# Transformer layer on eight cores: the last pair's input rows loaded ahead of w1, bias rows spread one by one, engine orders written anew

## Chip, cores and metric

One Trainium2 chip, 8 cores (two dies of four). Each core runs the same program on 8 of 64 graphs and holds all weights; no core talks to another. The metric is the device time in microseconds of the slowest core, lower is better.

## What is computed

One pre-norm transformer layer for graphs of 128 tokens with 256 channels, 8 heads of 32, and an MLP of 1024, all in float32:

```
nx  = layernorm(x, g1, b1)
q, k, v = nx @ Wq + bq, nx @ Wk + bk, nx @ Wv + bv      # 8 heads
s   = where(adj, q k^T / sqrt(32), -1e9)                # adj: 128 x 128 per graph
x   = x + softmax(s) v @ Wo + bo
x   = x + gelu(layernorm(x, g2, b2) @ W1 + b1) @ W2 + b2
```

## The kernel before

A core's 8 graphs are worked on in 4 pairs (256 tokens). Tokens lie on the 128 partitions for LayerNorm and softmax and on the free axis for the projections. A product that must keep float32 accuracy is three matmuls of rounded halves (hi by hi, lo by hi, hi by lo), so every weight and every normalised input is first split in an upper and a lower half; ScalarE and VectorE make the upper halves, GpSimd and VectorE the lower ones.

Each engine has its own hand-written list of steps, and counting semaphores tie them together; nothing else orders the work. A step waits at the head of its engine's list, and all behind it wait too. The stages of a pair i (graphs 2i and 2i+1) are:

- SP (L247 to L262) loads: first rows, column constants, the three bias rows (L250), wq, masks, rows of pair 1, wv, masks, rows of pair 2, wo, w1, rows of pair 3, w2. ScalarE's queue loads graph 1 and wk.
- VectorE: `pair_stats`, `variances`; GpSimd `inv_std` (L287, L290); VectorE `pair_norm` (L605).
- TensorE `transposed` (L906); ScalarE `transposed_out` (L425), VectorE `upper_half` (L613), GpSimd `lower_half` (L298).
- TensorE `keys`, `queries`, `values` (L880, L916, L922); ScalarE `keys_out` (L443) and `queries_out` (L449), VectorE `values_out` (L638).
- TensorE `scores` (L972), 32 matmuls for a pair; VectorE `scores_out` (L650) adds the mask and takes the minimum; ScalarE `exps` (L456); VectorE `reciprocals`; GpSimd `normalise` (L315).
- TensorE `weights_transposed(g, k)` (L986), four heads at a time into one PSUM bank. ScalarE's `weights_out` (L464) copies the first four heads out, and only then may the second four go in; VectorE's `weights_out` (L664) copies those.
- TensorE `weighted_values` (L999), `out_projection` (L1009); then the second LayerNorm, `transposed_2` (L1023), `n2_out` on ScalarE (L475), `up` (L1051) and `down` (L1070) with `gelu` on ScalarE.

Two things are done once at the start. `warm_up` (L885) runs matmuls of the identity that nobody reads: ten before the first rows are in, one behind that wait, and two behind the spreads (`WARM`, L40). `spread_biases` (L887) spreads the bias rows bv, bo and b2 over the partitions: matmuls with a single row of ones, bv and bo in one of 512 columns into bank 2 (L890), b2 in one of 256 columns into bank 3 (L892). It waits for all three rows. ScalarE's `bias_rows_out` copies them out (L412, L414), and `rows_done` counts the copies; the first `scores` wait for both, since they write banks 2 to 5.

The first pair's keys and first query half run in this order on TensorE:

```python
pe.wait_ge(x_in[0], 16)
warm_up(WARM[1])
transposed(0)
spread_biases()
warm_up(WARM[2])
project_upper(K, k_ps(0, 0), 0, 0)
```

Of the kernel before, what the change touches and what calls it, by code (L numbers as in the profile page):

```python
# [8 lines left out]
ACT = mybir.ActivationFunctionType  # L9
# [7 lines left out]
def build_gnn_layer(nc, x, adj, columns, wq, wk, wv, bv, wo, bo, w1, w2, b2, out):  # L17
# [22 lines left out]
    WARM = (10, 1, 2)  # L40
# [3 lines left out]
    with ctx:  # L44
# [3 lines left out]
        def sem(name):  # L48
            return ctx.enter_context(nc.semaphore(name))
# [120 lines left out]
        bias_in = sem("bias_in")  # L170
# [66 lines left out]
        def _(sp):  # L237
# [11 lines left out]
            for n, row in enumerate((bv, bo, b2)):  # L249
                sp.dma_start(bias_one[:, n, :], row.partition_broadcast(1)).then_inc(bias_in, 16)  # L250
# [6 lines left out]
            load_wide(wo_sb[:, :, :], wo, wo_in)  # L257
            sp.dma_start(mlp_raw[:, 0, :].rearrange("p (k c) -> p k c", k=KT),
                         w1.rearrange("(k p) n -> p k n", p=P)).then_inc(mlp_in[0], 16)
            load_pair(3)  # L260
# [14 lines left out]
        def _(pool):  # L275
# [43 lines left out]
            def add_out_bias(i):  # L319
                pool.wait_ge(rows_done, 1)  # L320
# [21 lines left out]
            def add_mlp_bias(i):  # L342
                pool.wait_ge(rows_done, 2)
# [11 lines left out]
            weights_lo(V, slice(0, 2))  # L355
            masks(1)
            lower_half(1)
            add_out_bias(0)
            inv_std(2)
            normalise(0, 0)  # L360
            masks(2)
            normalise(0, 1)
            normalise(1, 0)
            lower_half(2)
            normalise(1, 1)
            inv_std(3)
# [4 lines left out]
            mlp_lower(2)  # L371
            lower_half(3)
            normalise(3, 0)
            normalise(3, 1)
            normalise(4, 0)
            inv_std2(0)
            mlp_lower(3)
            normalise(4, 1)
            masks(3)
            add_out_bias(1)  # L380
            normalise(5, 0)
# [6 lines left out]
            add_mlp_bias(1)  # L388
            normalise(7, 0)
            add_out_bias(3)  # L390
            normalise(7, 1)
            inv_std2(2)
            add_mlp_bias(2)
            mlp_lower(4)
            mlp_lower(5)
            mlp_lower(6)
            mlp_lower(7)
            inv_std2(3)
# [3 lines left out]
        def _(act):  # L402
# [6 lines left out]
            def bias_rows_out(n):  # L409
                act.wait_ge(rows_mm, n + 1)  # L410
                if n == 0:
                    nc.scalar.activation(bias_rows[:, 0:2, :], halves_of(2), ACT.Copy).then_inc(rows_done, 1)  # L412
                else:
                    nc.scalar.activation(bias_rows[:, 2, :], bank[3][:, 0:H], ACT.Copy).then_inc(rows_done, 1)  # L414
# [82 lines left out]
            first_upper()  # L497
            weights_hi(Q)
            bias_rows_out(0)
            bias_rows_out(1)  # L500
            first_transposed_out()
            keys_out(0, [0])
            weights_hi(V)
            keys_out(0, [1])
# [6 lines left out]
            queries_out(1)  # L511
            weights_out(0)
            transposed_out(2)
            exps(1, 4, 8)
            weights_out(1)
            exps(2, 0, 7)
            keys_out(2)
            queries_out(2)
            exps(2, 7, 8)
            weights_out(2)  # L520
# [3 lines left out]
            exps(3, 1, 3)  # L524
            exps(3, 3, 8)
            exps(4, 0, 6)
            weights_out(3)
            keys_out(3)
            exps(4, 6, 8)
            exps(5, 0, 3)  # L530
            queries_out(3)
            exps(5, 3, 4)
            weights_out(4)
            exps(5, 4, 5)
            heads_out(1)
# [50 lines left out]
        def _(dve):  # L586
# [150 lines left out]
            first_lower(0)  # L737
# [486 lines left out]
```

## Time and profile before

| | us |
|---|---|
| median of 3 runs (lowest, highest) | 106.80 (106.47, 106.81) |
| the profiled execution | 106.55 |
| its span on the slowest core (core 5) | 104.8 |
| spans of the eight cores | 103.5 to 104.8 |
| busy on core 5: TensorE / VectorE / ScalarE / GpSimd | 99.2 / 76.3 / 74.7 / 53.4 |

The span runs from the first to the last instruction of a core; what lies around it is part of the execution's time. PE is TensorE, PEld its weight loads, DVE VectorE, ACT ScalarE, POOL GpSimd, SP the queue of loads and stores. In a timeline each row has the start in us from the span's start, the duration in us, the engine, the line, what is written and read, and the count; in square brackets stands the idle time ahead of it and what ended that. Matmuls are pipelined, so the distance from start to start says what one costs, and the duration more than that. A granted clock of 1.0 is TensorE at 2.4 GHz, 0.5 at 1.2 GHz.

### The profile page before, as it was taken

The numbers are of one execution on the slowest core, as the hardware profiler recorded it, in microseconds if no ns is written. First come the engines' busy times: TensorE is split into PE (matmuls) and PEld (weight loads), VectorE is DVE, ScalarE is ACT, GpSimd is POOL, SyncE is SP. The second block draws the span as 40 slices with busy tenths as digits, with TensorE's granted clock in tenths as the row PEclk, the third lists the DMA queues.
The fourth block names the chain that finished last, engine by engine and source line by source line (L and its number), as shares of the span: only waits on it lengthen the run. The fifth ranks groups of instructions, "written<-read, shape, count | busy, mean of one in ns | idle before, by whom it ended". The sixth has DMA issues, their size and how long they took to land.

```text
span 104.8 us, 2790 instructions; the slowest of 8 cores (103.5 to 104.8 us)
## 1 busy us (share of the span) xinstructions
PE 99.2 (95%) x942; PEld 93.7 (89%) x942; DVE 76.3 (73%) x287; ACT 74.7 (71%) x243; POOL 53.4 (51%) x66
## 2 busy tenths in 40 slices
PE   4989999799999999999999999999999999999990
PEld 4947989798988999899899997999999999999990
DVE  0378469989999989999899897998455865302551
ACT  3337449999999997994599935919899859307900
POOL 3125369969969999939784969396200000000000
PEclk9995799999999999999999999999999999999999
DMA  2699998000000000000000000000000202000023
GB/s 56 203 236 270 287 321 283 11 3 0 0 6 0 0 6 3 0 0 9 0 3 0 0 0 6 0 6 0 3 0 0 100 22 85 0 0 0 0 87 119
DMA packets 5060, 5.57 MB, mean 53 GB/s; under 512 B 563, under 2 KB 4790, under 8 KB 5046
## 3 DMA queue, kind: packets, MB, share of 16 engines
q1 hardware_dynamic: 4630, 5.00, 15.8%
q10 hardware_dynamic: 416, 0.39, 1.1%
q8 instruction: 8, 0.13, 0.5%
q14 instruction: 6, 0.05, 0.2%
HBM read 4.34 MB, written 1.05 MB: 51 GB/s over the span
## 4 chain that ended last, share of the span: by engine, by line
PE 75%; POOL 10%; ACT 4%; DMA 3%; DVE 2%; issue 2%; POOLq 0%; DVEq 0%
PE bank L1070 22%; PE bank L1051 22%; PE bank L1009 7%; PE bank L986 6%; PE bank L916 4%; POOL pw L315 3%; PE bank L880 3%; DMA xs<-in_x 3%; POOL nt_lo L298 2%; PE bank L972 2%; POOL rstd L290 2%; PE bank L999 2%; PE bank L1023 2%; ACT nt_sb L425 2%; PE bank L922 2%
## 5 line engine op out<-in xcount | busy, mean ns | idle before, releaser
L456 ACT ACTIVATE pw<-pw,min_z 128x128 f32<-128x128 f32 x64 | 24.9, 398 | 2.7 <-DVE min_z L650 2.7
L721 DVE TENSOR_TENSOR h_lo<-h_sb,h_hi 128x256 fp32r<-128x256 f32 x32 | 15.1, 479 | 12.9 <-ACT h_sb L493 12.9
L315 POOL TENSOR_TENSOR pw<-pw,rinv 128x512 f32<-128x512 f32 x16 | 16.7, 1049 | 4.3 <-DVE rinv L658 4.0
L1070 PE MATMUL bank<-mlp_hi,h_hi 128*128 128x256 f32 x64 | 18.4, 288 | 0.2 <-ACT n_sb L475 0.2
L1051 PE MATMUL bank<-n_hi,mlp_hi 128*128 128x256 f32 x64 | 18.6, 291 | 0.0
L1051 PE MATMUL bank<-n_lo,mlp_hi 128*128 128x256 f32 x64 | 18.1, 283 | 0.0
L1070 PE MATMUL bank<-mlp_lo,h_hi 128*128 128x256 f32 x64 | 18.1, 283 | 0.0
L1051 PE MATMUL bank<-n_hi,mlp_lo 128*128 128x256 f32 x64 | 18.1, 283 | 0.0
L1070 PE MATMUL bank<-mlp_hi,h_lo 128*128 128x256 f32 x64 | 18.1, 283 | 0.0
L650 DVE CUSTOM_DVE_ANT_0 pw<-bank,mask_add 128x128 f32<-128x128 f32 x64 | 14.4, 282 | 0.0
L1070 PEld LDWEIGHTS bank<-mlp_hi,h_hi 128*128 128x128 f32 x64 | 12.3, 192 | 0.5 <-DVE h_lo L721 0.4
L456 ACT ACTIVATION_READ_ACCUMULATOR pw<-pw,min_z 128x1 f32 x64 | 12.6, 196 | 0.0
L1051 PEld LDWEIGHTS bank<-n_hi,mlp_hi 128*128 128x128 f32 x64 | 12.3, 192 | 0.1
L1070 PEld LDWEIGHTS bank<-mlp_lo,h_hi 128*128 128x128 f32 x64 | 12.3, 192 | 0.0
L1051 PEld LDWEIGHTS bank<-n_hi,mlp_lo 128*128 128x128 f32 x64 | 12.3, 192 | 0.0
L1070 PEld LDWEIGHTS bank<-mlp_hi,h_lo 128*128 128x128 f32 x64 | 12.3, 192 | 0.0
L1051 PEld LDWEIGHTS bank<-n_lo,mlp_hi 128*128 128x128 f32 x64 | 12.3, 192 | 0.0
L329 POOL TENSOR_TENSOR mlp_lo<-mlp_raw,mlp_hi 128x512 fp32r<-128x512 f32 x8 | 10.7, 1348 | 2.7 <-DVE mlp_hi L680 2.7
L489 ACT ACTIVATE h_hi<-bank,cols 128x256 fp32r<-128x256 f32 x16 | 7.7, 483 | 5.0 <-PE bank L1051 4.9
L986 PE MATMUL bank<-ident,pw 128*128 128x128 f32 x64 | 9.8, 276 | 0.8 <-POOL pw L315 0.6
L916 PE MATMUL bank<-nt_hi,wqkv_hi 128*128 128x256 f32 x32 | 9.5, 318 | 0.0
L493 ACT ACTIVATE h_sb<-bank,cols 128x256 f32<-128x256 f32 x16 | 7.8, 485 | 1.7 <-DVE h_lo L721 1.7
(88 smaller groups left out, 238.4 us busy)
## 6 DMA issues: line engine op xcount, KB each, us to landing
mlp_raw<-in_w SPq DMA_DIRECT2D x2, 1024.0 KB, 10.3
xs<-in_x SPq DMA_DIRECT2D x3, 256.0 KB, 6.6
out<-xs SPq DMA_DIRECT2D x3, 256.0 KB, 2.2
qkv_raw<-in_wk ACTq DMA_DIRECT2D x1, 256.0 KB, 3.7
qkv_raw<-in_wq SPq DMA_DIRECT2D x1, 256.0 KB, 5.2
qkv_raw<-in_wv SPq DMA_DIRECT2D x1, 256.0 KB, 5.3
wo_sb<-in_wo SPq DMA_DIRECT2D x1, 256.0 KB, 7.3
out<-xs SPq DMA_DIRECT2D x2, 128.0 KB, 1.7
```

Source lines behind the costliest of these rows:

```text
L315: nc.gpsimd.tensor_tensor(pw[:, u, hs, :], pw[:, u, hs, :], rinv[:, u, hs].unsqueeze(2).to_broadcast([P, HPT, S]), ALU.mult).then_inc(p_do ...
L329: nc.gpsimd.tensor_tensor(mlp_lo[:, n, part], mlp_raw[:, n, part], mlp_hi[:, n, part].bitcast(FP32), ALU.subtract)\
L456: nc.scalar.activation(pw[:, u, h, :], pw[:, u, h, :], ACT.Exp, bias=min_z[:, u, h:h + 1], scale=-1.0, accum_out=sums[:, u, h:h + 1]).then ...
L489: nc.scalar.activation(h_hi[:, n % HB, :], sums_of, ACT.Gelu, bias=b1_cols[:, f:f + 1]).then_inc(h_hi_done, 1)
L493: nc.scalar.activation(h_sb[:, n % 2, :], sums_of, ACT.Gelu, bias=b1_cols[:, f:f + 1]).then_inc(gelu_done, 1)
L650: nc.vector.tensor_tensor_reduce(out=pw[:, u, h, :], in0=s_ps[j][:, g % 2, k, :], in1=mask_add[:, g, :], scale=-SCALE, scalar=3e38, op0=AL ...
L721: nc.vector.tensor_tensor(h_lo[:, n % HB, :], h_sb[:, n % 2, :], h_hi[:, n % HB, :].bitcast(FP32), ALU.subtract).then_inc(h_lo_done, 1)
L916: nc.tensor.matmul(dst, w[:, n, k, m * P:(m + 1) * P], nt_hi[:, i % 2, k, :], start=(k == 0 and w is wqkv_hi), stop=False)
L986: mm = nc.tensor.transpose(pt_ps[:, h, :], pw[:, g % NB, HPT * k + h, :], ident[:, :])
L1009: mm = nc.tensor.matmul(wo_ps[:, b, :], oT[:, b, k, :], wo_sb[:, k, :], start=(k == 0), stop=(k == KT - 1))
L1051: mm = nc.tensor.matmul(up_ps(i, f), a[:, k, outs], b[:, i % 2, k, :], start=(n == 0), stop=(n == len(terms) - 1))
L1070: mm = nc.tensor.matmul(y_ps(i, j), a[:, n % HB, toks], b[:, f, :], start=(f == 0 and u == 0), stop=(f == FT - 1 and u == 2))
```

## The change

Rows of pair 3 are loaded ahead of w1. Each bias row has its own semaphore and its own matmul of 256 columns, in bank 2, 3 and 2 again; the third waits until row 0 has been copied out and stands between the two halves of pair 0's queries. The warm-up behind the first rows' wait is gone; behind the first two spreads there are three instead of two. `bias_rows_out` copies one row a time, behind the key copies. The lists of GpSimd, ScalarE, VectorE and TensorE are reordered, as shown; left out are the lists' later parts, where the same kind of reordering goes on (on VectorE up to the third pair's MLP), and single context lines.

```diff
@@ -37,7 +37,7 @@
-WARM = (10, 1, 2)
+WARM = (10, 3)
@@ -145,6 +145,9 @@
+def rows_ps(n):
+    return bank[2 + n % 2][:, 0:H]
@@ -167,7 +170,7 @@
-bias_in = sem("bias_in")
+bias_in = [sem("bv_in"), sem("bo_in"), sem("b2_in")]
@@ -247,7 +250,7 @@
-    sp.dma_start(bias_one[:, n, :], row.partition_broadcast(1)).then_inc(bias_in, 16)
+    sp.dma_start(bias_one[:, n, :], row.partition_broadcast(1)).then_inc(bias_in[n], 16)
@@ -255,9 +258,9 @@
 sp.dma_start(adj_u8[:, 2:G, :], adj[:, 2:G, :]).then_inc(adj_in, 16)
 load_pair(2)
 load_wide(wo_sb[:, :, :], wo, wo_in)
+load_pair(3)
 sp.dma_start(mlp_raw[:, 0, :].rearrange("p (k c) -> p k c", k=KT),
              w1.rearrange("(k p) n -> p k n", p=P)).then_inc(mlp_in[0], 16)
-load_pair(3)
 sp.dma_start(mlp_raw[:, 1, :].rearrange("p (f c) -> p f c", f=FT),
              w2.rearrange("(f p) n -> p f n", p=P)).then_inc(mlp_in[1], 16)
 
@@ -317,7 +320,7 @@
-    pool.wait_ge(rows_done, 1)
+    pool.wait_ge(rows_done, 2)
@@ -340,7 +343,7 @@
-    pool.wait_ge(rows_done, 2)
+    pool.wait_ge(rows_done, 3)
@@ -353,49 +356,49 @@
 masks(0)
 inv_std(1)
 weights_lo(V, slice(0, 2))
+inv_std(2)
+lower_half(1)
 masks(1)
-lower_half(1)
 add_out_bias(0)
-inv_std(2)
+inv_std(3)
 normalise(0, 0)
+normalise(0, 1)
+lower_half(2)
+normalise(1, 0)
+normalise(1, 1)
 masks(2)
-normalise(0, 1)
-normalise(1, 0)
-lower_half(2)
-normalise(1, 1)
-inv_std(3)
 mlp_lower(0)
 normalise(2, 0)
 mlp_lower(1)
 normalise(2, 1)
-mlp_lower(2)
...
 inv_std2(1)
 normalise(6, 0)
 normalise(6, 1)
-add_mlp_bias(1)
+add_out_bias(3)
 normalise(7, 0)
-add_out_bias(3)
 normalise(7, 1)
 inv_std2(2)
-add_mlp_bias(2)
-mlp_lower(4)
 mlp_lower(5)
 mlp_lower(6)
+inv_std2(3)
 mlp_lower(7)
-inv_std2(3)
+add_mlp_bias(0)
+add_mlp_bias(1)
+add_mlp_bias(2)
 add_mlp_bias(3)
 
 @block.scalar
@@ -408,10 +411,7 @@
 
 def bias_rows_out(n):
     act.wait_ge(rows_mm, n + 1)
-    if n == 0:
-        nc.scalar.activation(bias_rows[:, 0:2, :], halves_of(2), ACT.Copy).then_inc(rows_done, 1)
-    else:
-        nc.scalar.activation(bias_rows[:, 2, :], bank[3][:, 0:H], ACT.Copy).then_inc(rows_done, 1)
+    nc.scalar.activation(bias_rows[:, n, :], rows_ps(n), ACT.Copy).then_inc(rows_done, 1)
 
 def weights_hi(n):
     act.wait_ge(qkv_in[n], 16)
@@ -495,13 +495,14 @@
 
 weights_hi(K)
 first_upper()
+first_transposed_out()
 weights_hi(Q)
+keys_out(0, [0])
+keys_out(0, [1])
 bias_rows_out(0)
 bias_rows_out(1)
-first_transposed_out()
-keys_out(0, [0])
+bias_rows_out(2)
 weights_hi(V)
-keys_out(0, [1])
 transposed_out(1)
 exps(0, 0, 1)
 exps(0, 1, 8)
@@ -509,57 +510,57 @@
 exps(1, 0, 2)
 exps(1, 2, 4)
 queries_out(1)
+transposed_out(2)
 weights_out(0)
-transposed_out(2)
 exps(1, 4, 8)
+exps(2, 0, 7)
 weights_out(1)
-exps(2, 0, 7)
+queries_out(2)
 keys_out(2)
-queries_out(2)
 exps(2, 7, 8)
-weights_out(2)
 transposed_out(3)
 exps(3, 0, 1)
 heads_out(0)
 exps(3, 1, 3)
...
 exps(7, 7, 8)
+weights_out(7)
 nc.scalar.activation(early[:, 1:2], ident[:, 0:1], ACT.Gelu)
 gelu(0, 0)
 gelu(0, 1)
-weights_out(7)
+gelu(0, 2)
+heads_out(3)
 n2_out(2)
-heads_out(3)
-gelu(0, 2)
 gelu(0, 3)
...
@@ -735,58 +736,59 @@
 weights_lo(K, 1)
 first_halves()
 first_lower(0)
+first_lower(1)
+weights_lo(Q, 0)
 pair_stats(1)
 variances(1)
-first_lower(1)
-weights_lo(Q, 0)
+first_query_out(0)
 pair_norm(1)
-first_query_out(0)
 first_query_out(1)
+pair_stats(2)
+variances(2)
 upper_half(1)
 scores_out(0, 0)
-pair_stats(2)
 scores_out(0, 1)
-variances(2)
+pair_stats(3)
+variances(3)
+scores_out(1, 0)
+pair_norm(2)
+values_out(0)
 reciprocals(0, 0)
-values_out(0)
-scores_out(1, 0)
+mlp_upper(0)
 reciprocals(0, 1)
-pair_norm(2)
+scores_out(1, 1)
+mlp_upper(1)
+values_out(1)
+upper_half(2)
+scores_out(2, 0)
 reciprocals(1, 0)
-scores_out(1, 1)
-pair_stats(3)
-upper_half(2)
 weights_out(0)
-values_out(1)
 reciprocals(1, 1)
-variances(3)
-scores_out(2, 0)
-mlp_upper(0)
 scores_out(2, 1)
+pair_norm(3)
+scores_out(3, 0)
+reciprocals(2, 0)
 weights_out(1)
-reciprocals(2, 0)
-scores_out(3, 0)
-pair_norm(3)
-mlp_upper(1)
+scores_out(3, 1)
+reciprocals(2, 1)
 mlp_upper(2)
-reciprocals(2, 1)
-scores_out(3, 1)
 upper_half(3)
+scores_out(4, 0)
+reciprocals(3, 0)
 values_out(2)
-reciprocals(3, 0)
-scores_out(4, 0)
 weights_out(2)
 scores_out(4, 1)
 reciprocals(3, 1)
...
@@ -884,12 +885,12 @@
     for _ in range(times):
         nc.tensor.matmul(warm_ps, ident[:, :], ident[:, :], start=True, stop=True)
 
-def spread_biases():
+def spread_bias(n):
     pe.wait_ge(ones_done, 1)
-    pe.wait_ge(bias_in, 48)
-    nc.tensor.matmul(bank[2][:, :], ones_one[:, :], bias_one[:, 0:2, :], start=True, stop=True)\
-        .then_inc(rows_mm, 1)
-    nc.tensor.matmul(bank[3][:, 0:H], ones_one[:, :], bias_one[:, 2, :], start=True, stop=True)\
+    pe.wait_ge(bias_in[n], 16)
+    if n > 1:
+        pe.wait_ge(rows_done, n - 1)
+    nc.tensor.matmul(rows_ps(n), ones_one[:, :], bias_one[:, n, :], start=True, stop=True)\
         .then_inc(rows_mm, 1)
 
 def transposed(i):
@@ -961,7 +962,7 @@
     if i > 0:
         pe.wait_ge(z_done, 2 * HEADS * i)
     else:
-        pe.wait_ge(rows_done, 2)
+        pe.wait_ge(rows_done, 3)
     for k in ks:
         pe.wait_ge(k_out, KT * i + k + 1)
         pe.wait_ge(q_out, KT * i + k + 1)
@@ -1077,16 +1078,17 @@
 pe.wait_ge(consts, 1)
 warm_up(WARM[0])
 pe.wait_ge(x_in[0], 16)
+transposed(0)
+spread_bias(0)
+spread_bias(1)
 warm_up(WARM[1])
-transposed(0)
-spread_biases()
-warm_up(WARM[2])
 project_upper(K, k_ps(0, 0), 0, 0)
 project_upper(K, k_ps(0, 1), 0, 1)
 project_lower(K, k_ps(0, 0), 0, 0)
 project_lower(K, k_ps(0, 1), 0, 1)
 project_upper(Q, q_ps(0, 0), 0, 0)
 project_lower(Q, q_ps(0, 0), 0, 0)
+spread_bias(2)
 project_upper(Q, q_ps(0, 1), 0, 1)
 project_lower(Q, q_ps(0, 1), 0, 1)
 transposed(1)
@@ -1095,24 +1097,24 @@
 values(0)
 second_keys()
 queries(1)
-weights_transposed(0, 0)
 transposed(2)
 values(1)
+weights_transposed(0, 0)
+scores(1)
 weights_transposed(0, 1)
-scores(1)
+keys(2)
 weights_transposed(1, 0)
-keys(2)
+queries(2)
 weights_transposed(1, 1)
-queries(2)
+transposed(3)
 weighted_values(0)
+scores(2)
 weights_transposed(2, 0)
-transposed(3)
 values(2)
-scores(2)
 weights_transposed(2, 1)
 out_projection(0)
+weights_transposed(3, 0)
 keys(3)
-weights_transposed(3, 0)
 queries(3)
 weights_transposed(3, 1)
 values(3)
@@ -1134,15 +1136,15 @@
 weights_transposed(6, 1)
 out_projection(2)
 up(1, 0)
+weights_transposed(7, 0)
 up(1, 1)
-weights_transposed(7, 0)
+weights_transposed(7, 1)
 up(1, 2)
-weights_transposed(7, 1)
+weighted_values(3)
 up(1, 3)
 transposed_2(2)
-weighted_values(3)
+out_projection(3)
 down(0, 0)
-out_projection(3)
 down(0, 1)
 down(0, 2)
 up(2, 0)
```

## Rows read from the trace of the kernel before

**Rows 1.** Waits of TensorE on core 5: total us, times, longest.

```profile
PE bank L986 <- POOL pw L315: 0.6, 1, 0.6
PE bank L906 <- DVE nx L605: 0.5, 1, 0.5
PE bank L1070 <- ACT n_sb L475: 0.2, 1, 0.2
```

**Rows 2.** All cores: span and mean granted TensorE clock.

```profile
core 2: 104.7 us, clock 0.983
...
core 5: 104.8 us, clock 0.984
core 6: 104.4 us, clock 1.000
```

**Rows 3.** Windows, core 5: PE, PEld, DVE, ACT, POOL busy; PEclk, DMA share, GB/s.

```profile
8.50:9.00 0.50, 0.50 (x3) 0.42 (x3) 0.29 (x2) 0.50 (x2) 0.26 (x1) 0.50 1.11 238
...
11.50:12.00 0.50, 0.50 (x6) 0.50 (x5) 0.50 (x2) 0.08 (x1) 0.00 (x0) 0.81 1.10 260
```

**Rows 4.** Timeline of TensorE, core 5, 6 to 14 us.

```profile
6.97 1.12 PE L890 MATMUL bank<-bias_one,ones_one 1*128 1x512 f32 x2
...
8.58 1.22 PE L885 MATMUL bank<-ident 128*128 128x128 f32 x4
9.45 0.56 PE L916 MATMUL bank<-nt_hi,wqkv_hi 128*128 128x256 f32 x1
...
10.24 0.41 PE L916 MATMUL bank<-nt_hi,wqkv_lo 128*128 128x256 f32 x1
10.45 0.41 PE L916 MATMUL bank<-nt_hi,wqkv_hi 128*128 128x256 f32 x1
...
11.95 0.28 PE L916 MATMUL bank<-nt_hi,wqkv_hi 128*128 128x256 f32 x1
...
13.39 0.60 PE L906 MATMUL bank<-ident,nx 128*128 128x128 f32 x4
```

**Rows 5.** Timeline of TensorE, core 6, 8 to 12 us.

```profile
8.40 0.59 PE L892 MATMUL bank<-bias_one,ones_one 1*128 1x256 f32 x2
8.92 0.71 PE L885 MATMUL bank<-ident 128*128 128x128 f32 x4
9.38 0.37 PE L916 MATMUL bank<-nt_hi,wqkv_hi 128*128 128x256 f32 x1
...
11.20 0.28 PE L916 MATMUL bank<-nt_hi,wqkv_hi 128*128 128x256 f32 x1
```

**Rows 6.** Timeline of ScalarE, core 5, 9 to 13 us.

```profile
9.05 0.38 ACT L414 ACTIVATE bias_rows<-bank 128x256 f32<-128x256 f32 x1
...
11.92 0.48 ACT L443 ACTIVATE k_sb<-bank,cols 128x256 f32<-128x256 f32 x1 [2.04 <-PE bank L922]
12.29 0.62 ACT L418 ACTIVATE wqkv_hi<-qkv_raw 128x512 fp32r<-128x512 f32 x1
```

**Rows 7.** Timeline of ScalarE, core 5, 24 to 29 us.

```profile
24.97 0.60 ACT L464 ACTIVATE pT<-bank 128x512 f32<-128x512 f32 x1 [0.20 <-PE bank L986]
25.46 0.39 ACT L456 ACTIVATE pw<-pw,min_z 128x128 f32<-128x128 f32 x1
...
28.16 0.82 ACT L443 ACTIVATE k_sb<-bank,cols 128x256 f32<-128x256 f32 x2
```

**Rows 8.** Timeline of TensorE, core 5, 26 to 36 us.

```profile
26.33 0.60 PE L986 MATMUL bank<-ident,pw 128*128 128x128 f32 x4
...
28.30 1.08 PE L999 MATMUL bank<-pT,v_sb 128*32 128x128 f32 x32
29.52 0.66 PE L986 MATMUL bank<-ident,pw 128*128 128x128 f32 x4
...
35.11 0.47 PE L916 MATMUL bank<-nt_hi,wqkv_hi 128*128 128x256 f32 x1
```

**Rows 9.** Timeline of VectorE, core 5: the statistics of pair 3.

```profile
22.13 0.75 DVE L592 BATCH_NORM_STATS2 stats<-xs 128x6 f32<-128x256 f32 x2
```

More of the change, by code:

```diff
@@ L370, in _ @@
             normalise(2, 1)
-            mlp_lower(2)
             lower_half(3)
             normalise(3, 0)
+            add_out_bias(1)
             normalise(3, 1)
+            mlp_lower(2)
+            masks(3)
             normalise(4, 0)
             inv_std2(0)
+            normalise(4, 1)
+            normalise(5, 0)
             mlp_lower(3)
[L378 to L381, printed above, removed]
             normalise(5, 1)
+            mlp_lower(4)
             add_out_bias(2)
-            add_mlp_bias(0)
             inv_std2(1)
@@ L524, in _ @@
             exps(3, 1, 3)
+            weights_out(2)
             exps(3, 3, 8)
             exps(4, 0, 6)
+            exps(4, 6, 8)
             weights_out(3)
             keys_out(3)
-            exps(4, 6, 8)
             exps(5, 0, 3)
@@ L532, in _ @@
             exps(5, 3, 4)
+            exps(5, 4, 5)
+            exps(5, 5, 8)
             weights_out(4)
-            exps(5, 4, 5)
             heads_out(1)
             n2_out(0)
-            exps(5, 5, 8)
+            weights_out(5)
             exps(6, 0, 1)
             exps(6, 1, 2)
-            weights_out(5)
             exps(6, 2, 8)
+            weights_out(6)
             heads_out(2)
-            weights_out(6)
             n2_out(1)
@@ L559, in _ @@
             gelu(1, 0)
-            n2_out(3)
             gelu(1, 1)
             gelu(1, 2)
+            n2_out(3)
             gelu(1, 3)
@@ L781, in _ @@
             residual(0)
-            reciprocals(4, 0)
             stats_2(0)
@@ L786, in _ @@
             mlp_upper(3)
+            reciprocals(4, 0)
+            scores_out(5, 0)
             weights_out(3)
+            mlp_upper(4)
             reciprocals(4, 1)
-            scores_out(5, 0)
             scores_out(5, 1)
@@ L798, in _ @@
             residual(1)
+            scores_out(6, 1)
             stats_2(2)
             stats_2(3)
+            up_out(0, 0)
             variances_2(1)
-            up_out(0, 0)
             weights_out(5)
-            scores_out(6, 1)
+            reciprocals(6, 0)
+            scores_out(7, 0)
             up_out(0, 1)
-            reciprocals(6, 0)
             up_out(0, 2)
@@ L817, in _ @@
             residual(2)
+            mlp_upper(5)
+            stats_2(4)
             reciprocals(7, 1)
-            up_out(1, 0)
-            stats_2(4)
             stats_2(5)
             variances_2(2)
-            mlp_upper(5)
+            up_out(1, 0)
             up_out(1, 1)
+            weights_out(7)
             split_h(0, 0)
+            split_h(0, 1)
+            up_out(1, 2)
             norm_2(2)
-            up_out(1, 2)
-            weights_out(7)
-            up_out(1, 3)
-            split_h(0, 1)
-            split_2(2)
             split_h(0, 2)
             mlp_upper(6)
-            mlp_upper(7)
+            up_out(1, 3)
+            split_2(2)
             residual(3)
+            split_h(0, 3)
             stats_2(6)
@@ L838, in _ @@
             variances_2(3)
-            split_h(0, 3)
             split_h(0, 4)
             split_h(0, 5)
+            split_h(0, 6)
             norm_2(3)
-            split_h(0, 6)
+            mlp_upper(7)
             split_h(0, 7)
@@ L851, in _ @@
             split_h(1, 6)
+            outputs(0)
             split_h(1, 7)
-            outputs(0)
             split_h(2, 0)
+            split_h(2, 1)
+            split_h(2, 2)
             split_2(3)
-            split_h(2, 1)
-            outputs(1)
-            split_h(2, 2)
             split_h(2, 3)
@@ L861, in _ @@
             split_h(2, 5)
+            outputs(1)
             split_h(2, 6)
```

2 lines of the change are left out of this document (removed).

## The prediction

> **What bounds the kernel now.** I read the page first: TensorE is busy for nearly the whole span (the table above). Its waits by releaser come next, and they are short: 0.6 us for GpSimd's normalised softmax rows, 0.5 for the first LayerNorm, 0.2 for the last ScalarE copy ahead of the first `down` [rows 1]. From about 20 us to the end TensorE runs back to back, so this change can only act in three places: the start up to the second transposes, the stretch from 19 to 35 us, and the 0.2 us at 65. The view of all cores comes third, because the slowest one is the time. Cores 5 and 2 are slowest and are the two of these three whose mean granted clock is below 1; core 6 ends 0.4 us earlier at a full clock [rows 2]. The half-microsecond windows show why: on core 5 the granted clock drops to 0.50 (1.2 GHz) soon after 8 us and is back between 11.5 and 12.0 [rows 3]. Before it fell, TensorE had warmed up, stood idle 0.5 us for the LayerNorm, transposed, and run matmuls of a single row (the bias spreads). The key projection then starts at 9.45 and runs almost wholly at half speed [rows 4].
>
> Durations below are from core 5 of this one execution, unless core 6 is named. Its own time is 106.55 us, 1.75 above its span; the median of the three runs shown is 106.80, 0.25 higher. A difference under 0.3% (0.32 us) can't be told from none here.
>
> **The start, up to the keys.** Before: from the end of the first transposes to the first key matmul two spreads and two warm-ups run, 6.97 to 9.45 [rows 4]. After: two spreads of 256 columns and three warm-ups. A 256-column spread takes 0.52 at full clock (8.40 to 8.92 on core 6), two warm-ups 0.46, so 0.23 each [rows 5]; at half clock two take 0.87, so 0.44 each [rows 4]. The spreads end at 6.97 + 1.04 = 8.01. If the clock falls at 8.3 as now, one warm-up is fast and two are slow: the keys start at 9.1 instead of 9.45. Of their twelve matmuls, which took 9.45 to 11.95 with the clock coming back on the way, all are now slow, 0.21 each (10.24 to 10.45 [rows 4]), with 0.1 for the fill: they end at about 11.75. Gain 0.20. The eleventh warm-up that stood ahead of the transposes cost nothing here, since TensorE then waited for the LayerNorm anyway.
>
> **The third spread, between the two halves of the first queries.** It has to wait for ScalarE to have copied row 0 out of the same bank, and that copy is now queued behind both key copies. ScalarE's first key copy starts at 11.92, 0.03 ahead of the end of the key matmuls, and the next instruction 0.37 later; a row copy takes 0.38 [rows 6]. So the row is out at 11.92 + 0.37 + 0.37 + 0.38 = 13.04 in the old frame, about 13.09 with the semaphore. TensorE is through the first query half 0.72 after the keys (half of 13.39 less 11.95 [rows 4]), at 12.67. It waits 0.42 and spreads for 0.52: 0.94, all on its path, with the second query half, the transposes of pair 1 and the first scores behind it. Ends: 0.52, if the wait is covered, and 1.46, if the spread runs wholly at half clock. I take 0.94, since every summand has its row. ScalarE's upper half of wv, behind the third row copy, is late next, by about 0.1 for the first values; the scores ahead of them set the softmax, so it costs nothing.
>
> **The middle.** Here the new order means to take out the 0.6 us wait for the normalised rows [rows 1] by putting other matmuls ahead. But the copy of graph 1's transposed weights on ScalarE, at 24.97, now stands behind seven exponentials of graph 2, which took 25.46 to 28.16, 2.70 [rows 7]. ScalarE's idle time ahead of that copy is 0.20, so the work in front of it ended at 24.77; with 2.70 more, less the 0.1 by which such instructions overlap, the copy starts at 27.4 and, 0.60 long, ends at 28.0. TensorE's second transposes of graph 1, at 26.33 now, wait for it, and 0.44 later, at 28.45, the same set of matmuls is done that is done at 28.30 now, where the weighted values start [rows 8]. The filled gap has become a wait for ScalarE, 0.15 worse. Next late are the transposes of pair 3: they wait for both query copies, which follow on ScalarE at 27.9 (0.82 for two, as for the key copies [rows 7]), so they start at 28.7, 0.25 late. The present wait ahead of graph 2's first transposes goes: the weighted values take 1.22 to the next block (28.30 to 29.52 [rows 8]), of which about 0.2 is wait. The blocks that follow are the same in both, 5.6 us (29.52 to 35.11 [rows 8]), but the transposes of pair 3 pay for a fill and the scores for the last score copy, some 0.1 together. So +0.15 + 0.25 - 0.2 + 0.1 = +0.3 at the end of the first output projection, which is 35.11 now. Ends: -1.0, if all waits of this stretch go, and +0.7, with two more waits as long as the 0.2 that stands there now.
>
> **The end of attention.** The last weighted values move ahead of an `up` block, so the LayerNorm copy has the output projection as cover: the 0.2 us wait [rows 1] goes. Gain 0.20, between 0 and 0.27. From there on TensorE's order is unchanged.
>
> **Costed at nothing.** The rows of pair 3 move ahead of w1 on SP's queue: their statistics now start at 22.13 without waiting for any transfer [rows 9], and even in their new place, some 5 us earlier, they stand behind score copies. w1's 1 MB lands later by the quarter of it that goes ahead; its first cast stands behind that. Pair 1's statistics move behind wq's lower half on VectorE: their reader, the second transposes, is itself 0.7 late. On GpSimd pair 3's LayerNorm factor goes ahead of the first normalised rows; TensorE now asks for these only behind pair 2's transposes and pair 1's values. Each bias row gets a semaphore of its own; the spreads began right behind the transposes already, so no row was late. The MLP bias additions at the end of GpSimd's queue have the whole first pair of the MLP as cover.
>
> **Sum**: -0.20 + 0.94 + 0.30 - 0.20 = +0.84; 106.55 + 0.84 = 107.4 us.
>
> **A rule weighed.** The rows show that core 5's clock fell after no idle time longer than 0.5 us [rows 1, 3]. The Trainium skill (TensorE: Matmul & The Clock Gate, "Why this matters for your kernels") ties a falling clock to long idle gaps between bursts of matmuls. By it the clock would fall in neither kernel, and the result would be the first rival's; the trace speaks against it.
>
> **Rivals.** *No core loses its clock.* For it: single-row matmuls shrink by a third ahead of the keys, with three warm-ups right before them. Against: idle time ahead of the transposes grows by a warm-up on cores like 5. Then a core like 6 is slowest [rows 2]. There the third spread goes, 0.52, and a warm-up is added, 0.23; the keys, 9.38 to 11.20 [rows 5], no longer wait for their lower halves, 12 matmuls at 0.12 (the twelve of the queries, 11.95 to 13.39 [rows 4]) and a fill of 0.1 instead of 1.82: 0.28. So -0.29 - 0.28 + 0.94 + 0.30 - 0.20 = +0.47, less between nothing and the 0.44 of a slow warm-up, as the eleventh no longer stands ahead of the transposes; I take 0.2: 104.4 + 0.27 + 1.75 = 106.4 us.
> *The middle pays after all*, the other side: ScalarE reaches graph 1's second copy by the time TensorE is through pair 2's queries, at about 27.0; below that point the waits go, 0.7 around the normalised rows, 0.21 at the weighted values and about 0.1 at the scores, so -1.0 in place of +0.3: -0.46, 106.1 us. For it: VectorE's score copies come earlier. Against: ScalarE had only 0.2 us idle [rows 7].
> *The clock falls later*, when half of the keys are through: the start gains 0.6 instead of 0.2, 107.0 us, no difference.
> That the earlier load does nothing by itself is part of the forecast.
>
> **Chances.** The clock falls on two of eight cores now; I see no row by which that ends, so some core of eight very likely still does. Forecast 0.50, clock later 0.20, no fall 0.15, middle pays 0.15. Faster by over 0.3% (below 106.48): all of the last and a good half of the third, 0.23. Within: 0.20, the rest of the third and the forecast's low edge, 0.31. Slower: 0.46. The range leaves out most of "middle pays" (0.12) and the forecast's top (0.06): 106.2 to 107.9, the upper end from 1.46 for the third spread. The forecast's own range is 107.0 to 107.8.
>
> **What would show it.** Right: TensorE waits some 0.4 us for a row copy between the query halves; the second transposes of graph 1 wait for ScalarE's L464; the wait at 65 is gone; a core at 1.2 GHz during the keys. Wrong: no clock below 1 on any core, or the first output projection of core 5 ending before 35 us.

## The result and the profile after

The changed kernel takes 108.53 us, the median of four executions from 107.67 to 108.66, beside 106.81 for the kernel before: ratio 1.0152, interval 1.0096 to 1.0207. In a second set (e5 below) it took 108.15, ratio 1.0117, interval 1.0089 to 1.0145. So it is slower by 1.2 to 1.5%, on the side that was forecast (107.4) and beyond its range (106.2 to 107.9). The profiled execution took 108.54, with a span of 106.7. Times here and below are medians of all executions of a kernel, while ratios, intervals and counts of cores leave out executions that were slow as a whole (over 1.5% above the fastest of the same kernel, or with one die over 1% longer at a lower clock; four of eleven in e1).

The view of all cores of the changed kernel shows where to look: in [rows 2] two cores had a mean clock below 1 and the longest span was 104.8; now it is 106.7.

```profile
core 0: 106.7 us, clock 0.984
core 1: 105.8 us, clock 0.984
core 2: 106.0 us, clock 0.984
core 3: 105.8 us, clock 0.999
core 4: 105.0 us, clock 1.000
core 5: 105.8 us, clock 0.984
core 6: 106.6 us, clock 0.984
core 7: 104.3 us, clock 1.000
```

Five cores of eight have lost their clock for a while, and the slowest is not core 5 but core 0. Core 7, which kept it, ends at 104.3; it ended at 104.2 before. Core 3 kept it too and still ends at 105.8: its first rows came late (its first statistics start at 4.55 us, on core 7 at 3.36). So this one execution shows two things that make a core late. Over all executions the cores with a full clock are 0.6 longer than before (the table below); the rest of the slowdown is on the others.

TensorE's timeline on core 7 of the changed kernel, full clock throughout (the number in brackets is the idle time ahead of an instruction and who ended it; a warm-up or a spread counts as two matmuls):

```profile
6.07 0.67 PE L907 MATMUL bank<-ident,nx 128*128 128x128 f32 x4
6.67 1.13 PE L893 MATMUL bank<-bias_one,ones_one 1*128 1x256 f32 x4
7.73 0.94 PE L886 MATMUL bank<-ident 128*128 128x128 f32 x6
8.42 0.36 PE L917 MATMUL bank<-nt_hi,wqkv_hi 128*128 128x256 f32 x1
...
11.15 0.67 PE L893 MATMUL bank<-bias_one,ones_one 1*128 1x256 f32 x2 [0.20 <-ACT bias_rows L414]
11.75 0.38 PE L917 MATMUL bank<-nt_hi,wqkv_hi 128*128 128x256 f32 x1
...
12.56 0.60 PE L907 MATMUL bank<-ident,nx 128*128 128x128 f32 x4
```

And on core 0, the slowest, first VectorE, then TensorE:

```profile
4.41 0.75 DVE L593 BATCH_NORM_STATS2 stats<-xs 128x6 f32<-128x256 f32 x2 [4.41 <-DMA xs<-in_x]
```

```profile
2.74 3.33 PE L886 MATMUL bank<-ident 128*128 128x128 f32 x15
7.12 0.67 PE L907 MATMUL bank<-ident,nx 128*128 128x128 f32 x4 [1.05 <-DVE nx L606]
7.72 1.13 PE L893 MATMUL bank<-bias_one,ones_one 1*128 1x256 f32 x4
8.78 1.23 PE L886 MATMUL bank<-ident 128*128 128x128 f32 x6
9.66 0.56 PE L917 MATMUL bank<-nt_hi,wqkv_hi 128*128 128x256 f32 x1
10.02 0.41 PE L917 MATMUL bank<-nt_hi,wqkv_lo 128*128 128x256 f32 x1
...
13.50 0.67 PE L893 MATMUL bank<-bias_one,ones_one 1*128 1x256 f32 x2
14.10 0.38 PE L917 MATMUL bank<-nt_hi,wqkv_hi 128*128 128x256 f32 x1
...
14.91 0.60 PE L907 MATMUL bank<-ident,nx 128*128 128x128 f32 x4
```

The windows of core 0 give the granted clock (the third number from the end):

```profile
7.50:8.00 0.50, 0.50 (x4) 0.33 (x3) 0.50 (x3) 0.21 (x1) 0.00 (x0) 1.00 0.84 250
8.00:8.50 0.50, 0.50 (x4) 0.38 (x3) 0.50 (x2) 0.37 (x2) 0.00 (x0) 1.00 1.01 346
8.50:9.00 0.50, 0.50 (x4) 0.22 (x3) 0.47 (x2) 0.50 (x2) 0.00 (x0) 1.00 0.97 304
9.00:9.50 0.50, 0.50 (x5) 0.50 (x5) 0.50 (x2) 0.50 (x2) 0.00 (x0) 0.77 0.89 242
9.50:10.00 0.50, 0.50 (x4) 0.50 (x3) 0.50 (x3) 0.07 (x1) 0.35 (x1) 0.50 1.03 188
...
12.50:13.00 0.50, 0.50 (x6) 0.50 (x5) 0.00 (x0) 0.50 (x3) 0.00 (x0) 0.82 0.93 238
```

Read side by side: on core 0 the first rows were there at 4.41 (first statistics; 3.45 in the trace of before), so the first transposes wait 1.05 us and start at 7.12 instead of 6.07. I put that lateness down to this execution and not to the change: the loads ahead of it are in the same order, and in the profiles of all other runs, e5 among them, the first statistics start between 3.19 and 4.07. From a little after 9.2 to about 12.7 the clock is at 0.50 (1.2 GHz). That stretch covers the whole key projection and the first two matmuls of the queries: from the first key matmul to the third spread 3.84 us (9.66 to 13.50) instead of 2.73 (8.42 to 11.15). The second transposes start at 14.91 instead of 12.56, 2.35 later: 1.05 by the rows, 1.11 by this stretch and 0.19 by the warm-ups ahead of it. Core 0's span is 2.4 longer than core 7's; nothing of what it lost in the start is made good later.

Core 5, the core of the forecast, in the list of TensorE's waits by releaser and in its timeline:

```profile
PE bank L907 <- DVE nx L606: 0.8, 1, 0.8
PE bank L893 <- ACT bias_rows L414: 0.3, 1, 0.3
PE bank L923 <- POOL nt_lo L301: 0.3, 1, 0.3
PE bank L1000 <- issue: 0.2, 1, 0.2
PE bank L987 <- ACT pT L464: 0.2, 1, 0.2
PE bank L907 <- ACT q_sb L449: 0.2, 1, 0.2
```

```profile
7.88 1.65 PE L886 MATMUL bank<-ident 128*128 128x128 f32 x6
9.18 0.56 PE L917 MATMUL bank<-nt_hi,wqkv_hi 128*128 128x256 f32 x1
...
12.80 0.67 PE L893 MATMUL bank<-bias_one,ones_one 1*128 1x256 f32 x2 [0.35 <-ACT bias_rows L414]
...
14.21 0.60 PE L907 MATMUL bank<-ident,nx 128*128 128x128 f32 x4
...
25.62 0.50 PE L923 MATMUL bank<-nt_lo,wqkv_hi 128*128 128x256 f32 x2 [0.29 <-POOL nt_lo L301]
28.91 0.63 PE L987 MATMUL bank<-ident,pw 128*128 128x128 f32 x4 [0.15 <-ACT pT L464]
29.70 0.65 PE L907 MATMUL bank<-ident,nx 128*128 128x128 f32 x4 [0.15 <-ACT q_sb L449]
...
36.72 0.60 PE L987 MATMUL bank<-ident,pw 128*128 128x128 f32 x4
...
42.44 1.08 PE L1000 MATMUL bank<-pT,v_sb 128*32 128x128 f32 x32
```

Its window in which the clock fell:

```profile
7.50:8.00 0.50, 0.50 (x3) 0.14 (x2) 0.50 (x2) 0.44 (x1) 0.00 (x0) 0.76 0.95 271
```

The waits of [rows 1] for GpSimd's softmax rows (0.6) and for the last ScalarE copy ahead of the first `down` (0.2) are gone; 0.3 for a bias row's copy, 0.3 for GpSimd's lower half of pair 2, 0.2 for graph 1's second weights copy and 0.2 for pair 2's queries have come. Against before, core 5 is 0.82 late at the second transposes (14.21, 13.39 in [rows 4]), 1.61 at the end of the first output projection (36.72, 35.11 in [rows 8]), 1.44 at the weighted values of pair 1 (42.44; the row of before stands below) and 1.06 at its last output (VectorE, 103.24 against 102.18); its span is 1.0 longer.

```profile
41.00 1.08 PE L999 MATMUL bank<-pT,v_sb 128*32 128x128 f32 x32
```

### The profile page after: what moved, and what is told of

The parts are those of the page before. It is cut to its first block, busy times and chain, and to the rows that moved or that the text cites. A ratio compares the mean times of both kernels' runs of the same rounds, so it can differ in the third digit from the quotient of the medians.

```text
span 106.7 us, 2798 instructions; the slowest of 8 cores (104.3 to 106.7 us)
## 1 busy us (share of the span) xinstructions
PE 100.5 (94%) x944; PEld 94.6 (89%) x944; DVE 78.3 (73%) x287; ACT 75.5 (71%) x244; POOL 54.0 (51%) x66
## 3 DMA queue, kind: packets, MB, share of 16 engines
HBM read 4.34 MB, written 1.05 MB: 51 GB/s over the span
## 4 chain that ended last, share of the span: by engine, by line
PE 69%; DVE 0%; issue 0%
PE bank L1052 22%; PE bank L1071 22%; PE bank L1010 6%; PE bank L987 5%; PE bank L1000 4%; PE bank L881 3%; PE bank L973 2%; PE bank L1024 2%; PE bank L917 2%; PE bank L923 1%; PE bank L907 1%; DVE xs L730 0%
## 5 line engine op out<-in xcount | busy, mean ns | idle before, releaser
L722 DVE TENSOR_TENSOR h_lo<-h_sb,h_hi 128x256 fp32r<-128x256 f32 x32 | 18.3, 593 | 11.4 <-ACT h_sb L493 11.3
L456 ACT ACTIVATION_READ_ACCUMULATOR pw<-pw,min_z 128x1 f32 x64 | 13.4, 209 | 0.0
L917 PE MATMUL bank<-nt_hi,wqkv_lo 128*128 128x256 f32 x32 | 8.9, 300 | 0.0
```

Of the source, the lines that this page charges most:

```text
L456: nc.scalar.activation(pw[:, u, h, :], pw[:, u, h, :], ACT.Exp, bias=min_z[:, u, h:h + 1], scale=-1.0, accum_out=sums[:, u, h:h + 1]).then ...
L722: nc.vector.tensor_tensor(h_lo[:, n % HB, :], h_sb[:, n % 2, :], h_hi[:, n % HB, :].bitcast(FP32), ALU.subtract).then_inc(h_lo_done, 1)
L917: nc.tensor.matmul(dst, w[:, n, k, m * P:(m + 1) * P], nt_hi[:, i % 2, k, :], start=(k == 0 and w is wqkv_hi), stop=False)
```

## The experiments

Each execution gives the span and the mean granted clock of eight cores. A core counts here as having lost its clock when that mean is below 0.99 (it is then mostly 0.984; in every profile the low stretch lies between 7.5 and 13.5 us). "Others" and "lost" are the medians of the spans. The kernel before ran beside each set: 106.81, 106.85, 106.79 and 106.53 us.

| kernel | us | ratio to before (95%) | clock lost | others | lost |
|---|---|---|---|---|---|
| before, beside e1 to e4 | 106.81 | | 48 of 192 | 104.0 | 104.9 |
| changed | 108.53 | 1.0152 (1.0096 to 1.0207) | 10 of 32 | 104.6 | 106.05 |
| e5 changed again | 108.15 | 1.0117 (1.0089 to 1.0145) | 8 of 24 | 104.65 | 106.15 |
| e1 new start only | 107.91 | 1.0069 (1.0031 to 1.0107) | 9 of 56 | 104.6 | 105.9 |
| e2 old start, new rest | 107.19 | 1.0041 (1.0009 to 1.0073) | 20 of 88 | 104.1 | 105.0 |
| e3 changed, eleventh warm-up | 106.89 | 1.0031 (1.0000 to 1.0063) | 1 of 80 | 104.6 | 106.5 |
| e4 changed, free third spread | 107.66 | 1.0091 (1.0059 to 1.0124) | 5 of 32 | 104.3 | 105.8 |
| e6 e3 and e4 together | 106.71 | 1.0027 (0.9968 to 1.0086) | 4 of 40 | 104.5 | 105.95 |
| e7 before, twelve warm-ups | 106.29 | 0.9943 (0.9918 to 0.9967) | 0 of 40 | 104.0 | |
| e8 biases by load | 107.69 | 1.0072 (1.0030 to 1.0113) | 0 of 40 | 105.0 | |
| e9 e7 and earlier load | 106.41 | 0.9972 (0.9950 to 0.9994) | 3 of 80 | 104.0 | 105.0 |
| e10 e7 and new rest | 106.49 | 0.9980 (0.9942 to 1.0017) | 4 of 88 | 104.25 | 105.55 |
| e11 new start, eleventh kept | 106.95 | 1.0023 (0.9992 to 1.0055) | 2 of 80 | 104.45 | 106.15 |
| e12 loads, LayerNorm first | 107.09 | 1.0043 (1.0017 to 1.0069) | 0 of 88 | 104.9 | |
| e13 changed, five behind | 108.43 | 1.0153 (1.0105 to 1.0202) | 6 of 32 | 105.0 | 106.5 |
| e14 before, thirteen warm-ups | 106.49 | 1.0001 (0.9985 to 1.0018) | 1 of 88 | 104.0 | 105.4 |
| e15 before, four behind | 107.10 | 1.0058 (1.0036 to 1.0079) | 14 of 48 | 104.0 | 105.15 |

Over all executions counted, the kernel before lost the clock on 143 of 592 cores (24%), the changed one on 18 of 56 (32%). With so few executions, and 9 of 56 in e1, which has the same start, that does not show that the changed kernel loses it more often. But in each of its seven executions counted the slowest core is one that lost its clock.

### Which part: the start or the rest

**e1.** The kernel before, with the start of the changed one; TensorE's part is shown, and the start of ScalarE's and VectorE's lists goes with it:

```diff
-WARM = (10, 1, 2)
+WARM = (10, 3)
-warm_up(WARM[1])
 transposed(0)
-spread_biases()
-warm_up(WARM[2])
+spread_bias(0)
+spread_bias(1)
+warm_up(WARM[1])
...
 project_lower(Q, q_ps(0, 0), 0, 0)
+spread_bias(2)
```

> The kernel before with only the start of the changed one: a semaphore, a spread and a copy for each bias row, the third spread between the two halves of the first queries, three warm-ups behind the first two spreads and none behind the first rows' wait, and the new start of the ScalarE and VectorE lists; everything from the transposes of pair 1 on, and the order of the loads, is that of before. Theory: the start alone makes the difference, because the granted clock now falls on more cores, and later, so that the keys and the first queries run at 1.2 GHz. Then 108.3 to 108.6 us, some core dipping in nearly every run, and its second transposes beginning past 14 us. Rival (the new order from pair 1 on, or the earlier load, costs a microsecond): 106.8 to 107.4 us.

Measured: 107.91, below what was expected and above the rival. More cores with a fallen clock, as expected, did not show (9 of 56). The cores that kept their clock are 0.6 us longer than before, those that lost it 1.0. The executions of this one kernel show by themselves what a loss is worth: the three in which no core lost its clock took 106.82 to 107.16, the four with a loss 107.79 to 108.19. In the profile two cores lost it, with second transposes at 14.40 and 14.31; the other six started theirs at 12.63 to 13.03.

**e2.** The complement:

```diff
-WARM = (10, 3)
+WARM = (10, 1, 2)
+warm_up(WARM[1])
 transposed(0)
-spread_bias(0)
-spread_bias(1)
-warm_up(WARM[1])
+spread_biases()
+warm_up(WARM[2])
...
-spread_bias(2)
```

> The complement of the run above: the changed kernel with the start of the kernel before (all bias rows spread ahead of the keys, one warm-up behind the first rows' wait and two behind the spreads), and the new order from pair 1 on and the earlier load of pair 3 kept. Theory: 106.6 to 107.0 us, within 0.3% of before, since from the second transposes to the end the two kernels measured 91.7 and 91.8 us. Rival: 107.8 to 108.5 us.

Measured: 107.19, somewhat over what was expected: the rest isn't free, but both kinds of cores are only 0.1 above before. It loses the clock as often as before (20 of 88).

### The eleventh warm-up and the third spread

**e3.**

```diff
-WARM = (10, 3)
+WARM = (10, 1, 3)
 pe.wait_ge(x_in[0], 16)
+warm_up(WARM[1])
 transposed(0)
```

> The changed kernel with one warm-up behind the wait for the first rows put back ahead of the first transposes. If the idle time ahead of those transposes is what lets the clock fall, fewer cores dip (in the four runs of the changed kernel 10 of 32 did) and the time falls to about 107.0 us; if the idle time is not it, the same 108.3 to 108.6 us with as many dips.

Measured: one warm-up takes the time from 108.15 to 108.53 down to 106.89, and the clock is lost on 1 core of 80. The cores that keep it are as long as in the changed kernel (104.6). So the warm-up buys nothing but the clock, and that is worth 1.3 to 1.6 us.

**e4 and e6.** The third spread into a bank that no copy has to leave first, alone and with the eleventh warm-up:

```diff
 def rows_ps(n):
-    return bank[2 + n % 2][:, 0:H]
+    return bank[2 + n // 2][:, (n % 2) * H:(n % 2 + 1) * H]
...
-    if n > 1:
-        pe.wait_ge(rows_done, n - 1)
```

> The changed kernel with the third spread in the same place, but written to a bank of its own, so that it waits for no copy. By my sum the wait costs 0.3 to 0.4 us of TensorE's path on every core: second transposes 0.3 to 0.4 us earlier on cores without a dip and the time 0.3 us less, 108.2. If the wait also belongs to what keeps the clock down, fewer or shorter dips and more than 0.8 us less; if the wait is covered, no difference.

> The changed kernel with both earlier edits: the eleventh warm-up back, and the third spread written to a bank of its own, so that it waits for no copy. If the two costs are separate, their gains add: no more than one core-execution in ten dips, cores without a dip at 104.3 us as with the free third spread alone, and 106.5 to 106.6 us, no worse than before. If the free spread brings the dips back, 107 us or more.

Measured: e4 shortens the cores with a full clock by 0.3, as expected of the wait; the 0.5 to 0.9 that it takes off the time also holds fewer clock losses (5 of 32), of which these few executions can't say whether the edit made them fewer. In e6 the gains don't add: 106.71 beside 106.89, and four cores of 40 lost their clock. Its interval takes in both cases.

**e5.** The changed kernel again.

> The changed kernel as it is, again, for more executions to count. Theory: two to four in ten of its core-executions with a fallen clock, at least one in nearly every execution, those cores 1.3 to 2.4 us longer than the others, and 107.7 to 108.6 us. If the first four executions were unlucky, 107.0 to 107.5 us with dips no more frequent than before (a quarter).

Measured: as the first: a third of the cores, at least one in each execution compared. Between the medians a lost clock costs 1.5 us here and 0.9 in the kernel before. Why it costs more was not isolated; the traces only suggest it: on cores with a full clock the kernel before also waits for the lower halves of the keys, which hides part of the difference there, while the changed kernel's third spread stands on the path at either clock.

### The place of the warm-up

**e7, e14, e15, e13** change only the count of warm-ups: ahead of the first transposes (e7, e14) or behind the spreads (e15, e13).

```diff
-WARM = (10, 1, 2)    # before
+WARM = (10, 2, 2)    # e7
+WARM = (10, 3, 2)    # e14
+WARM = (10, 1, 4)    # e15
-WARM = (10, 3)       # changed
+WARM = (10, 5)       # e13
```

> The kernel before with one more warm-up ahead of the first transposes, twelve instead of eleven, and nothing else. If the warm-ups' end decides about the clock there too, dips become rarer than a quarter of the core-executions and the time falls to 106.0 to 106.5 us. If what protects is only the three warm-ups behind the two spreads of the changed kernel, dips stay at a quarter and the time at 106.8 us, or up to 0.2 more from the extra warm-up.

> The kernel before with thirteen warm-ups ahead of the first transposes instead of eleven. With twelve no core-execution of 40 dipped and the time was 106.29 us, so a thirteenth can only cost: up to 0.23 on cores whose warm-ups are fast by then and 0.42 on those where they run at half clock; 106.3 to 106.7 us, no dips. If twelve was lucky, some dips still and a gain from the thirteenth: 106.0 to 106.3 us.

> The kernel before with eleven warm-ups ahead and four instead of two behind the spreads. If the place ahead of the transposes matters, dips stay near a quarter and two more warm-ups cost 0.2 to 0.5 us: 107.0 to 107.3 us. If the place does not matter, dips go as with twelve ahead, and the time is 106.3 to 106.7 us.

> The changed kernel with two more warm-ups, but behind the two spreads (five instead of three) and none more ahead of the first transposes. If it is the idle time ahead of the transposes that matters, the dips stay at about three core-executions in ten, and the time at 108 us or up to 0.5 more. If any two full matmuls more between the warm-ups' end and the keys do, dips go to one in ten or fewer, and the time to 107.0 to 107.4 us (the 106.9 of the run with the eleventh back, and up to 0.5 for two warm-ups).

Measured: ahead, one more all but ends the losses in the kernel before as well (0 of 40 cores in e7; 3 of 80 and 4 of 88 in e9 and e10 below, which also have twelve), and 106.29 us is faster than both kernels; a thirteenth adds nothing. Behind, two more do nothing clear for the clock (14 of 48 and 6 of 32, beside 24% and 32%) and cost 0.6 us in e15; in e13 the cores with a full clock are 0.4 longer. The place matters. TensorE on core 1 of e15, and its windows:

```profile
4.66 1.28 PE L885 MATMUL bank<-ident 128*128 128x128 f32 x8
6.52 0.76 PE L906 MATMUL bank<-ident,nx 128*128 128x128 f32 x4 [0.58 <-DVE nx L605]
7.21 1.12 PE L890 MATMUL bank<-bias_one,ones_one 1*128 1x512 f32 x2
8.18 0.69 PE L892 MATMUL bank<-bias_one,ones_one 1*128 1x256 f32 x2
8.80 2.07 PE L885 MATMUL bank<-ident 128*128 128x128 f32 x8
10.53 0.56 PE L916 MATMUL bank<-nt_hi,wqkv_hi 128*128 128x256 f32 x1
```

```profile
8.00:8.50 0.50, 0.50 (x3) 0.18 (x1) 0.47 (x2) 0.49 (x2) 0.06 (x1) 1.00 0.78 219
8.50:9.00 0.50, 0.50 (x3) 0.20 (x2) 0.50 (x1) 0.50 (x2) 0.50 (x1) 0.54 0.87 197
```

The clock is down soon after 8.5, and the warm-ups behind the spreads begin at 8.80: here they come after the fall and only run at half speed. So it is on three of the four cores that lost the clock in this profile. On core 0 it fell only near 9.0, with warm-ups running since 8.41, and on core 6 of the changed kernel near 10.0, after all three warm-ups. So coming too late is not the whole reason why filler there does not help; the rest was not isolated. Ahead of the fall stand idle time, four transposes and the single-row spreads, and there one warm-up more helps.

### What the rest costs with the clock kept

**e9, e10, e11** build on kernels that keep it: the earlier load alone, the new rest, and the new start.

```diff
 load_wide(wo_sb[:, :, :], wo, wo_in)    # e9, on e7
+load_pair(3)
 ...
-load_pair(3)
-WARM = (10, 1, 2)    # e10, on e2
+WARM = (10, 2, 2)
-WARM = (10, 3)       # e11, on e1; warm_up(WARM[1]) ahead of transposed(0)
+WARM = (10, 1, 3)
```

> The kernel before with twelve warm-ups ahead (106.29 us and no dips) and one part of the change: the rows of pair 3 loaded ahead of w1. I costed the earlier load at nothing, as their statistics never waited for it: 106.1 to 106.5 us. Rival: w1 lands later by the 256 KB ahead of it and its first cast waits, so that the GpSimd halves behind it hold up the softmax: 106.6 us or more.

> The changed kernel with the start of the kernel before and twelve warm-ups: the new order from pair 1 on and the earlier load, with no dips to blur it. By my sum the middle costs 0.3 and the end gives back 0.2, so 106.3 to 106.6 us; second transposes to the end 91.7 to 91.9 us. If the middle paid, 105.8 us or less; if the new waits (0.3 for GpSimd's lower half of pair 2, 0.2 for ScalarE's weights of graph 1, 0.2 for pair 2's queries, 0.2 for VectorE's weights) are not made good, 106.9 us or more.

> The kernel before with the new start alone and the eleventh warm-up kept, which leaves the third spread between the query halves as the start's cost without dips. At most one core-execution in ten dips; second transposes at 12.5 to 13.3 us, half a microsecond later than with twelve warm-ups and the old start, and 106.6 to 106.9 us. If the start costs nothing once the clock stays up, 106.3 us.

Measured, against the 106.29 of e7: the load 0.1, which is nothing that these runs can tell apart (106.41); the rest 0.2 (106.49; its cores 0.25 longer); the new start 0.7 (106.95, just above what was expected; cores 0.45 longer).

### Without any spread

**e8 and e12** load each bias row to all 128 partitions and drop the three matmuls and copies; both have four warm-ups behind the first transposes. e8 is the changed kernel otherwise, with eleven warm-ups ahead; e12 stands on the rest of the kernel before, with twelve, and puts pair 1's LayerNorm ahead.

```diff
+sp.dma_start(bias_rows[:, n, :], row.partition_broadcast(P)).then_inc(bias_in[n], 16)
-spread_bias(0)
-spread_bias(1)
-spread_bias(2)
...
+pair_norm(1)              # e12, VectorE
 first_query_out(0)
-pair_norm(1)
...
+inv_std(1)                # e12, GpSimd
 masks(0)
-inv_std(1)
```

> The changed kernel with the eleventh warm-up back and no spreads at all: each bias row is spread over the 128 partitions by its own load (128 KB each: the first behind wv, the second behind pair 3's rows, the third behind w2), the three matmuls and three ScalarE copies go, and four warm-ups stand behind the first transposes. The third spread, 0.29, and its wait, 0.2 to 0.3, leave TensorE's path; two early spreads, 1.06, and three warm-ups, 0.69, become four warm-ups, 0.92, so that the keys wait for the split LayerNorm instead. If the loads are covered, second transposes at 11.3 to 11.7 us, no dips, and 105.7 to 106.2 us. If the extra 128 KB delays pair 2's rows or the values wait for their bias row, 106.5 us or more.

> The kernel before with the biases spread by their loads (behind wo; the third behind w2), so without spreads and their copies, with twelve warm-ups ahead of the first transposes and four behind, the new start of the VectorE and ScalarE lists, and pair 1's LayerNorm put ahead: its factor before the first masks on GpSimd, its normalisation before the first query copy on VectorE, which is what the second transposes waited 1.3 us for when the spreads went. Expected: second transposes at 11.8 to 12.3 us on every core, no dips, 105.6 to 106.0 us. If the LayerNorm of pair 1 stays the limit, 106.3 us or more.

Measured: no clock lost in 128 cores, keys from 7.7 us on, and yet slower than before: 107.69 and 107.09. In e8 the second transposes waited 1.3 us for pair 1's LayerNorm on core 0, and TensorE on core 3, the longest, 2.5 us in three waits for LayerNorms. In e12 they do start at 12.0 to 12.4, but their second half waits 0.85 more. VectorE and GpSimd on core 0 of e12:

```profile
11.56 1.94 DVE L594 TENSOR_SCALAR nx<-xs,mv,rstd 128x256 f32<-128x256 f32 x2 [1.09 <-POOL rstd L288]
```

```profile
11.61 0.40 POOL L307 TENSOR_SCALAR mask_add<-adj_u 128x256 f32<-128x256 uint8 x1
12.10 1.26 POOL L301 TENSOR_TENSOR wqkv_lo<-qkv_raw,wqkv_hi 128x512 fp32r<-128x512 f32 x1
```

The two normalisations take 1.94 us beside GpSimd's first mask and its subtraction; on core 7 of the changed kernel, with GpSimd idle then, two took 0.74. The Trainium skill (SBUF — State Buffer, "Who interferes with whom") says that VectorE and GpSimd share one pair of ports under an exclusive lock; these rows agree. The spreads had been the cover of this wait. That an order which keeps the two apart would win was not tried.

## Why the prediction failed, step by step

**The step that failed** is the sentence "the eleventh warm-up that stood ahead of the transposes cost nothing here". I priced it by its time and not by what it does to the clock. e3 shows what it is worth: put back, it takes off 1.3 to 1.6 us. I took it that some core would lose its clock with that warm-up or without, as in the kernel before. The runs say otherwise: with eleven ahead the new start lost the clock on 7 cores of 200 (e3, e6, e11), with ten on 27 of 112 (the changed kernel and e1), which is as often as the old start with eleven. So the new start would have all but ended the losses, and leaving out the warm-up brought them back.

Since my sum did count a fallen clock on core 5, that step alone doesn't give the number. **With it went the assumption** that the slowest core would again be one like core 5, losing the clock at the same place. It is now any of a third of the cores, and in the profiled execution the worst are those where the first rows come late besides, by all that the profiles show a matter of chance (core 0: transposes 1.05 us later than on core 7, keys and queries 1.11 longer). My two sums, with a fallen clock and without, lie 1.0 apart (107.4 and 106.4); measured are 1.3 to 1.6, counted from the 106.89 of e3. So of the 0.75 to 1.1 that were missed, 0.5 is the new start at a full clock, and 0.3 to 0.6 the price of the clock. My upper end came from the third spread alone and had no term for this. By runs: 106.3 with the clock kept (e7), plus 0.6 to 0.7 for the new start (e11, 106.95), nothing that can be measured for the rest on top of it (e3, 106.89), plus 1.3 to 1.6 for the lost clocks: 108.2 to 108.5. Losing the clock costs the kernel before 0.5 of its 106.8 by the same count.

**Core 5 by itself** came out near the forecast, +1.0 in the span against +0.84, in part because misses offset each other.
- *Start.* Keys at 9.18 (9.1 forecast), but by luck: the clock fell near 7.8 and not at 8.3, so all three warm-ups were slow (7.88 to 9.18), not two, while the spreads were through earlier and the clock was back ahead of the last key matmuls. The third spread waited 0.35 and took 0.6 (0.42 and 0.52). Second transposes +0.82 (+0.74).
- *Middle.* ScalarE's L464 and the query copies became waits, as forecast, of 0.15 each. But I took the blocks after the first gap as unchanged, and missed 0.29 for GpSimd's lower half of pair 2 and 0.17 ahead of the first weighted values. Measured +0.79 at the end of the first output projection (1.61 less the 0.82 of the start), not +0.30; by the weighted values of pair 1 it is +0.62.
- *End.* The 0.2 wait went. From those weighted values to the end 0.38 came back, 0.2 forecast; the other 0.18 I can't assign.
- *Costed at nothing.* For the earlier load that holds (e9). The other terms put at nothing, but for the eleventh warm-up, were not tried one by one.

**The rivals.** "No core loses its clock" was to give 106.4; e3 is that case but for one core in 80, and gives 106.89: its cores are 0.6 longer than those of before with a full clock, where my sum made +0.27 of core 6, or +0.47 with the eleventh warm-up kept, as in e3. "The middle pays" is out: e10 is no faster than e7, and core 5 lost there. "The clock falls later" happened on cores 0 and 6, but not cheaply: their keys had started later too, so it covered at least as much work as before (on core 0 all of the keys).

**The rule weighed.** By the Trainium skill (TensorE: Matmul & The Clock Gate, "Why this matters for your kernels") long idle gaps bring the clock down, and I set it aside as the clock fell after 0.5 us of waiting. The runs bear out its direction in part, where I had dropped it. In the profiles of the kernels with the new start and ten warm-ups ahead (changed, e1, e4, e5, e13: 40 cores), the eleven cores with the longest idle time ahead of the transposes, 0.68 to 1.14 us, hold ten of the eleven that lost the clock; and one matmul there undoes the loss. But core 3 of the changed kernel kept its clock after 1.11 us and core 1 of the kernel before after 0.89, and on core 2 of the kernel before it fell without a wait above 0.2 us. So the length of the idle time alone doesn't decide, and what does is not shown.

## What to carry to other kernels

A filler matmul has two prices, its time and the clock that it holds; before calling one free, look at whether a core near it runs at 0.50, on all cores and in several executions, not on one. Where the slowest of eight cores is the time, a loss that hits a quarter of the cores is paid in nearly every execution, so a bound must take the worst core's sum, with the late transfer and the lost clock together. And the place of filler counts: ahead of the weak stretch one warm-up more held the clock, behind it two more did not.

## What was not expected of the hardware

- The clock fell while TensorE was listed as busy: on core 0 of the changed kernel every half-microsecond from 7.5 to 9.0 shows 0.50 of 0.50, through the spreads and the first warm-up behind them, and the next a granted 0.77.
- One warm-up ahead of the first transposes nearly decides it: with it the new start lost the clock on 7 cores of 200, without it on 27 of 112.
- Two more, some 2 us later, change nothing that shows (14 of 48 with them, 24% over all without).
- Two VectorE normalisations took 1.94 us instead of 0.74 beside GpSimd work of 0.40 and 1.26.
